# The vectors and the first weight are loaded through ScalarE's DMA queue instead of SyncE's, in a four-layer graph network

### Which function is being tuned?

```python
x = _layernorm(x + _L0_gnn_ref(x, adj, W, bias, prelu_a), axis=-1)   # out = adj @ (x @ W) + bias; PReLU
x = _layernorm(x + _L1_gnn_ref(x, adj, eps, W1, b1, W2, b2))         # ((1 + eps) x + adj @ x) through a 2-layer MLP
x = _layernorm(x + _L2_gnn_ref(x, nodemask, adj, W))                 # attention, scores weighted by adj
x = _layernorm(x + _L3_gnn_ref(x, adj, ...))                         # 17-tap convolution, message passing, GRU gate
```

### What does the change do?

The load of `first` is issued by ScalarE, after its load of the bias rows, on ScalarE's DMA queue. SyncE issues the loads of both graphs of pair a one after the other. All other orders are as before.

```diff
@@ SyncE
-            def load_first():
-                sp.dma_start(first[:, :], vec_w0).then_inc(sem("first_in"), 16)
...
             load_x_adjt(a, 0)
-            load_first()
             load_x_adjt(a, 1)
             load_x_adjt(b, 0)
             load_x_adjt(b, 1)
@@ ScalarE
+            def load_first():
+                act.dma_start(first[:, :], vec_w0).then_inc(sem("first_in"), 16)
...
             load_bias()
+            load_first()
             copy_u0(a, 0)
             positive_part(a, 0)
```

### What does the profiler show before the change?

The page is one execution under the profiler, slowest core; times in us unless marked ns, Lnnn a source line. Parts: engine busy times, 40 slices in busy tenths (PEclk is TensorE's granted clock), DMA queues, the critical chain, the costliest instruction groups (busy, mean ns, idle before and its releaser), DMA issues.

```text
span 92.0 us, 1602 instructions; the slowest of 8 cores (90.5 to 92.0 us)
## 1 busy us (share of the span) xinstructions
PE 80.3 (87%) x523; PEld 73.1 (79%) x523; DVE 63.6 (69%) x198; ACT 56.9 (62%) x138; POOL 56.7 (62%) x103
## 2 busy tenths in 40 slices
PE   3997799999999699999999999999999999994000
PEld 3975598899886499499999999999999999992000
DVE  0752799988386798797919559089842495989930
ACT  4112565582857999999894746696650475547450
POOL 6698193754898954899677820907220420989970
PEclk9999999999999999999999999999999999999755
DMA  1999999992000000000000000000000000000113
GB/s 20 261 198 259 267 328 302 326 308 110 4 0 0 7 0 0 0 7 0 0 0 0 0 7 0 0 0 0 0 0 7 0 0 0 4 0 0 57 57 114
DMA packets 2460, 6.08 MB, mean 66 GB/s; under 512 B 274, under 2 KB 1042, under 8 KB 2324
## 3 DMA queue, kind: packets, MB, share of 16 engines
q1 hardware_dynamic: 2448, 5.98, 21.9%
q10 hardware_dynamic: 4, 0.01, 0.1%
HBM read 5.46 MB, written 0.52 MB: 65 GB/s over the span
## 4 chain that ended last, share of the span: by engine, by line
PE 57%; POOL 19%; DMA 8%; ACT 6%; DVE 3%; issue 3%; SPq 1%; POOLq 1%
PE bank L1340 21%; DMA x_adjt<-in_x_adj_t 8%; PE bank L1380 7%; PE bank L1165 4%; PE bank L1285 3%; POOL rstd L383 3%; PE bank L1187 3%; POOL room L395 3%; POOL rstd L367 3%; POOL w_raw L406 3%; POOL room L398 3%; PE bank L1216 2%; PE bank L1316 2%; PE bank L1226 2%; PE bank L1202 2%
## 5 line engine op out<-in xcount | busy, mean ns | idle before, releaser
L1340 PE MATMUL bank<-conv_h,w_hi 128*128 128x256 f32 x52 | 15.5, 298 | 0.0
L1340 PE MATMUL bank<-conv_h,w_lo 128*128 128x256 f32 x52 | 14.7, 283 | 0.0
L1340 PE MATMUL bank<-conv_l,w_hi 128*128 128x256 f32 x52 | 14.7, 282 | 0.0
L353 POOL TENSOR_TENSOR w_lo<-w_raw,w_hi 128x384 fp32r<-128x384 f32 (+1 forms) x13 | 12.9, 1004 | 2.7 <-ACT w_hi L633 2.7
L414 POOL TENSOR_TENSOR room<-room 96x512 f32<-96x512 f32 x4 | 5.9, 1475 | 7.8 <-ACT room L561 7.8
L1340 PEld LDWEIGHTS bank<-conv_h,w_hi 128*128 128x128 f32 x52 | 9.9, 190 | 0.1
L1340 PEld LDWEIGHTS bank<-conv_h,w_lo 128*128 128x128 f32 x52 | 9.8, 189 | 0.1
L1340 PEld LDWEIGHTS bank<-conv_l,w_hi 128*128 128x128 f32 x52 | 9.8, 189 | 0.0
L367 POOL TENSOR_TENSOR rstd<-var_eps,minus_half 128x2 f32<-128x2 f32 x12 | 9.3, 778 | 0.5
L395 POOL TENSOR_SCALAR room<-room 128x256 f32<-128x256 f32 (+1 forms) x5 | 3.7, 733 | 9.2 <-ACT room L611 9.1
L361 POOL TENSOR_SCALAR var_eps<-stats 128x2 f32<-128x2 f32 x12 | 3.1, 258 | 8.2 <-DVE stats L819 7.8
(11 more groups left out here) (154 smaller groups left out, 258.8 us busy)
## 6 DMA issues: line engine op xcount, KB each, us to landing
x_adjt<-in_x_adj_t SPq DMA_DIRECT2D x4, 384.0 KB, 7.3
w_raw<-in_w_split SPq DMA_DIRECT2D x1, 1280.0 KB, 13.4
adj<-in_adj SPq DMA_DIRECT2D x2, 512.0 KB, 13.4
w_raw<-in_w_split SPq DMA_DIRECT2D x1, 576.0 KB, 16.1
mask<-in_mask SPq DMA_DIRECT2D x2, 256.0 KB, 12.1
out_x<-room SPq DMA_DIRECT2D x3, 128.0 KB, 1.7
w_all<-in_w_full SPq DMA_DIRECT2D x1, 320.0 KB, 8.3
out_x<-room SPq DMA_DIRECT2D x2, 64.0 KB, 1.6
```

What stands on the lines that cost most here:

```text
L353: pool.tensor_tensor(w_lo[:, lo * P:hi * P], w_raw[:, lo * P:hi * P], w_hi[:, lo * P:hi * P].bitcast(F32), ALU.subtract).then_inc(sem("w_p ...
L1340: op = pe.matmul(out.rearrange("p (g n) -> p g n", g=2), block_of(wp, w), part[which][:, :, k:k + half], start=(at == 0 and n == 0 and gro ...
```

### What were the times without the change?

| | before |
|---|---|
| median of 3 runs | 93.54 us (93.5 to 93.81) |
| the profiled execution's own time | 93.83 us |
| its span, slowest core (core 4) | 92.0 us |
| spans of the 8 cores | 90.5 to 92.0 us |
| TensorE busy | 80.3 us (87%) |
| VectorE, ScalarE, GpSimd busy | 63.6, 56.9, 56.7 us |
| read from HBM in all | 5.46 MB |

### Did it help?

New time over old: 1.0129, so slower.

The changed kernel takes 94.97 us (median of 11 runs) against 93.62 us for the kernel before (11 runs). Their ratio is 1.0129, 95% interval 1.0088 to 1.0171: slower by 1.3%, outside the forecast range of 92.8 to 93.9 us. In one of the 11 runs of the changed kernel (101.87 us) the cores of one die showed a granted clock of 0.82 to 0.89; ratios here leave such runs out.

What follows compares the result with a forecast made beforehand. The prediction took the arrival of graph 1 of pair a to bound the kernel where the change acts. Of 0.47 us earlier issue, 0.2 to 0.4 would arrive: 93.54 - 0.25 = 93.3 us, range 92.8 to 93.9.

Steps and rivals of the forecast that it cites:

- What bounds the start: Kernel start: TensorE's next layer 0 products wait for graph 1 of pair a, 7.13 us of transfer, until 8.81 us.
- Graph 1 lands sooner: Load of graph 1 of pair a: of the 0.47 us earlier issue, 0.2 to 0.4 us reaches its landing.
- The cap of 0.50 us: TensorE before graph 1: idle from 8.31 to 8.81 us, so at most 0.50 us can be won.
- It may slip by over 2 us before it costs anything: Small load of vectors and first weight: in use at 4.63 us, needed by TensorE at 7.18, so over 2 us slack.
- Only beside the big loads instead of ahead of them: DMA engines, 98% busy: the small load's 74.5 KB, 0.29 us at 255 GB/s, still move, interleaved with the large loads.
- The way to the other side: Second queue's small rows slow graph 0 and products at 7.18 by 0.5 us or more: 93.9 us; slower's chance 0.22.
- No table work on ScalarE until long after: ScalarE, issuing the small load from about 1.3 us: no table or data work waits on that path until long after.

### Why was the prediction wrong?

**Main cause, shown.** The change makes the kernel 1.3% slower because the 74.5 KB tile of vectors and first weight lands at about 7.2 us instead of 4.6 us (median of eight cores), and its readers on GpSimd and VectorE stand in fixed orders ahead of the first norm. Issued by SyncE behind graph 1 in a single queue, the tile was nearly as late (in use at 6.8 us) and the kernel as slow (1.2% over before). With an unused copy on ScalarE's queue, and the tile itself as early as before, the kernel was 0.4% faster than before. With the new loads kept and only those readers moved behind the first statistics it was 0.3% slower than before, so the fixed orders carry 0.9 to 1.0 of the 1.3 points (by the median span over cores and runs, 0.7 to 0.8 of 1.2 us). The same moves with the old loads gave 0.15% under before, within its interval, so the gap between the two ways to load is down from 1.3% to about 0.4%. Which of the two engines' orders weighs more is open, as their readers were moved together. What remains fits the direct wait of TensorE for the weight, by one chain of waits of the run with the new loads and moved readers: there the tile landed at 8.39 us and TensorE's products began at 8.44. That last share was not measured by itself, and it is no larger than the 0.4% by which the unused copy moved the time.

**What bounds the start: partly right.** The prediction took TensorE's wait for graph 1 on the slowest core (until 8.81 us) as what bounds it. On the slowest core that was so. Over the eight cores TensorE began graph 1 between 7.14 and 8.81 us, and its products waited for the load on three of them only (0.50, 0.54 and 0.90 us). But VectorE waited for the same load on six cores, 0.82 to 1.83 us, before its sums for graph 1, and these stand ahead of graph 0's residual. So the arrival of graph 1 held six cores, on all of them through VectorE, which the prediction did not read; on cores 3 and 6 it held neither engine.

**Graph 1 lands sooner: the direction right, the size too small.** The estimate was 0.2 to 0.4 us. On core 4 graph 1 landed at 7.2 us instead of 8.77, about 1.5 us sooner; over the cores the landings went from between 5.4 and 8.8 us to between 6.8 and 7.3 us. TensorE started it 0.52 us sooner there (8.81 to 8.29 us), but over all cores no sooner: its median start went from 8.06 to 8.10 us, as on most cores the weight had become the later arrival. The cap of 0.50 us that the prediction set on the gain was TensorE's on core 4, and TensorE's start there moved by about that.

**"It may slip by over 2 us before it costs anything": the step that failed, twice over.** It put the cost of a later tile at nothing. First, the size of the slip was never estimated. It was 2.9 us on core 4 (4.63 to 7.55 us) and 2.1 to 3.3 us over the eight cores, more than the slack on each. Second, the slack was read from TensorE alone, which needs the weight at 7.18 us. The tile had an earlier reader: GpSimd began the self weights at 4.63 us, as soon as the tile was there. VectorE waits for their result before it touches graph 0, and GpSimd itself has seven small parameter steps between them and its first reciprocal root. On core 0 the tile slipped by 2.69 us (4.52 to 7.21). The first self-weight instruction took 0.63 us instead of 1.54 (why is open), so the self weights were ready 1.79 us later. VectorE had 1.06 us of idle time there, its wait for graph 1. Its four sums ended 0.63 us later and its residual of graph 0 started 0.64 us later; the first scaling moved by 0.90 and the span of that core by 0.8. So the tile's slack by VectorE's path was near 2.1 us on core 0. In the same way it was 2.6 us on core 4, where the residual moved by 0.30 us, and only 0.9 us on core 6, where VectorE had no wait for graph 1 and the residual moved by 1.86 us. That "over 2 us" came near the truth on the core that was read is luck: the path was another, and other cores had less.

**"Only beside the big loads instead of ahead of them": wrong in effect.** A load of 74.5 KB issued at 1.28 us landed 6.2 us later, 0.2 us behind the 384 KB that SyncE had issued at about 1.15 us. An unused copy of it on the same queue at the same time, with a small load issued just before it by SyncE, took 3.7 us at most. And with ScalarE's two loads exchanged, so that it was issued at 0.72 us, ahead of graph 1, it took 3.7 to 4.8 us on the four cores read. So the load behaved as if it stood in one line with SyncE's, in order of issue. Truly in one line behind graph 1 it was even in use a little sooner, at 6.1 to 7.0 us on seven cores, against 7.1 to 7.6 us in the changed kernel. The Trainium skill, page "DMA: Bandwidth & Descriptors", section "Queues, rings and completion order", says that each DMA engine takes turns between the queues it has work for, a whole packet from one queue before it goes to the next. The trace agrees in so far as both queues move in the same microseconds (74 packets of SyncE's queue and 41 of ScalarE's between 4 and 5 us on core 4). No run here varied the length of a turn or shows which queue an engine served when, so why the small load ended beside the large one is open.

**The way to the other side that was named did not happen.** It had graph 0 slowed by the small rows. Graph 0 landed 3.8 us after its issue instead of 3.5, and TensorE's products with the weight waited 0.70 us for the weight, not for graph 0 (both on core 4).

**No table work on ScalarE until long after: not so in the trace, at no cost.** On core 4 ScalarE loaded its function table from 1.29 us, for 1.28 us. The issue of the tile moved that to 1.68 us, and its first copy started at 6.49 us, against 6.66 us before.

### What carries over to other kernels?

Before a load is moved, list all its readers, with the wait that each ends today; the slack is the smallest along any of them, through the fixed orders behind it, and not that of the largest engine. Here a second queue did not carry a small load past a large one that was issued before it: keep a small load that is read early ahead of the large ones in order of issue, and see what an exchange makes late in its turn. Read the start of a kernel on all cores: a wait on the slowest one may be absent on the rest.

### What did the runs show of the hardware?

- The same 74.5 KB on the same queue, issued at the same time, took 3.1 to 3.7 us to land when the other queue had just been given a small load, and 5.7 to 6.2 us when it had been given 384 KB. In another execution with the same loads as the latter it was 5.7 to 7.1 us.
- 9 KB of bias rows were in use 1.6 to 2.3 us after their issue when issued first (cores 0 to 3), and 3.4 to 4.7 us after it when issued at 1.16 us behind a small load and beside the large ones. With the two small loads exchanged the kernel took 1.0221 of the time before, against 1.0129; the intervals (1.01 to 1.0342 and 1.0088 to 1.0171) overlap.
- A second queue with 74.5 KB of unused data cost nothing: 0.9963 of the time before.
- GpSimd's first self-weight instruction, 128 x 128 numbers, took 0.63 us on all eight cores of the changed kernel, where it began after 7 us, and 0.69 to 1.54 us in the kernel before, where it began at 4.2 to 5.2 us. What ran beside it was not varied.
